# Eight instead of eleven visits of whole-array matmuls between the score slots of an attention batch, on one Trainium2 core

## The chip, the cores and the metric

The kernel is one program on one NeuronCore of a Trainium2 chip, written by hand with one instruction stream and explicit semaphores for each engine: TensorE (PE in the rows, its weight loads PEld), VectorE (DVE), ScalarE (ACT), GpSimd (POOL) and SyncE (SP, which only issues DMAs). The metric is the device time of one execution in microseconds (us), the median of several runs.

## The reference, cut to what matters

Six pre-norm residual stages act on x of 8 batches by 256 tokens by 128 features. The first and the fifth are attention with 16 heads of 8 features each (the fifth takes its keys and values from a context); the change touches only these two. The sixth ends with a router over tokens.

```
x = x + MHA16(layernorm(x))                     # pass 1: per batch b, 16 heads, head size 8
x = x + attention, one head; + FFN; + causal attention, one head     # the middle, not touched
x = x + MHA16(layernorm(x), keys/values = ctx)  # pass 2: per batch, 16 heads
x = x + light_ffn(x) + heavy_ffn(top 128 tokens by a score)
# MHA16: for each head h: P = softmax(q_h k_h^T / sqrt(8)); out_h = P v_h; out = concat(out_h) @ W_out + b
# score: s = x . routing_token, then 49 iterations of a coordinate descent over the 256 tokens of a batch
```

## The kernel before

Both sixteen-head passes run in the same loop (`lo` is 0 for pass 1 and 8 for pass 2, for which batches are numbered 8 to 15). A **step** i of the loop has 16 **score slots**, h = 0 to 15. In slot h, TensorE computes two things side by side in its lower and upper 64 rows: the scores of head h of batch i, transposed, for the softmax (L1172, into one of two buffers s2_ps), and the scores of head h of batch i+1, only for their row maxima (L1181, into one of three buffers s1_ps). Each is two matmuls. In the text S10 is slot 10, and a slot's start is that of its first matmul.

- ScalarE takes each s2_ps through an exponential (`exps`, L537, exps 10 for slot 10). Slot c can't start before exps c-2 is done, because of the two buffers.
- VectorE reduces each s1_ps to row maxima (`row_max`, L809). Slot c can't start before reduction c-3 is done.
- The maxima go by a transpose on TensorE (`max_transpose`, L1166), a copy on ScalarE (L572) and a DMA into the stacked operand that the next step's scores read.

Between slots TensorE makes **visits** to work that uses the whole array: the weighted sum of four heads (`weighted_sum`, L1218, four in a step: after the slots 5, 9, 13 and the next step's 1), the maxima's transposes (after 3 and 10), the transposes of the last batch's output (`u_transpose`, L1229, after 3; `o_transpose`, L1235), its output projection (`out_project`, L1247), and for batch x = i+3 (the one that is **prepared**) the transposes of the normalised x (`xn_transpose`, L1120), the projections of q and k (`qk_project`, L1128, L1132) and of v (`v_project`, L1155). In pass 2 there is also `xr_transpose` (L1241) for the router of batch i-2. Several visits share the buffer prep_ps, and `prep_free` is the wait for the ScalarE copy that empties it.

VectorE also does, at fixed slots: layernorm statistics and application (L775, L778, L786), the softmax division (L818, L820), the residual (L828), and in pass 2, for batch i-2: `z_norm_stats` at slot 3, `z_apply` at slot 7 (L909) and `z_route` (two products with the routing vector, L922, and two scalings, L928; all their operands lie in SBUF). GpSimd in the same steps: after z_apply it adds a bias (L491), and then runs `split`, which cuts q and k of the prepared batch into three bf16 parts in four whole-tile operations (L346, L348, L349, L351).

The order of everything is written out by hand as `if h == ...` lines in one loop for each engine. A batch is prepared in the steps 0 to 6 of pass 1 (in 5 and 6 it is one of the one-head stage, with q alone) and 8 to 12 of pass 2. The router's work runs from step 10 on. So all of it meets in the steps 10, 11 and 12.

Of the kernel before, what the change touches and what calls it, by code (L numbers as in the profile page):

```python
# [35 lines left out]
B, S, D = 8, 256, 128  # L36
# [9 lines left out]
G = 4  # L46
# [28 lines left out]
def build(nc, t):  # L75

    ctx = ExitStack()
    with ctx:
# [184 lines left out]
        def has(n, lo):  # L263

            return lo <= n < lo + B
# [265 lines left out]
        def _(act):  # L531
# [70 lines left out]
            def xrT_copy(b):  # L602
                act.wait_ge(xrT_psum, b + 1)
                act.activation(xrT[:, S * b:S * b + S], prep_ps[:, 0, :], ACT.Copy).then_inc(xrT_ready, 1)
# [8 lines left out]
            def oT_copy(n):  # L613
                act.wait_ge(oT_psum, n + 1)
                if n >= 2:
                    act.wait_ge(y_psum, n - 1)
                act.activation(oT[:, n % 2, :], out_ps[:, 0:S], ACT.Copy).then_inc(oT_ready, 1)
# [38 lines left out]
            for lo in MANY:  # L656
                if lo == B:

                    for i in range(B, 3 * B + 1):
                        expert = i == FFN_STEP  # L660
                        if expert:
                            probT_copy(i - 1)
                            softmax_exps(i)
                            f_xnT_copy()
                            expert_gelus(0, 4)
                            for n in ahead(i, 1):
                                qk_copy(n)
                            expert_gelus(4, 6)
                            for n in ahead(i, 2):
                                xnT_copy(n)  # L670
                            expert_gelus(6, NF)
                        else:
                            if B <= i - 1 < 3 * B:
                                probT_copy(i - 1)
                            if i == B:
                                u_copy(B - 1)
                            for n in ahead(i, 1):
                                qk_copy(n)
                            if i < 3 * B:
                                softmax_exps(i)  # L680
                            for n in ahead(i, 2):
                                xnT_copy(n)
                            if i == B:
                                oT_copy(B - 1)
                ups = 0
                kv_done = 0 if lo == 0 else B

                for i in steps_of(lo):
                    x = prepared(i, lo)
                    for h in range(H):  # L690
                        if has(i, lo):
                            exps(i, h)
                        if i == 2 * B and h in UP_AT:
                            if ups == 0:
                                act.wait_ge(d_in, 96)

                                act.wait_ge(s2_psum, 2 * H * B)
                            hidden(0, ups)
                            ups += 1
                        if h == 1 and has(i - 1, lo):  # L700
                            u_copy(i - 1)
                        if h == 3 and has(i, lo):
                            max_copy(i, 1)
                        if h == 4 and has(i, lo):
                            place_max(i, 1)
                        if h == 3 and x is not None:
                            xnT_copy(x)
                        for _ in range(KV_AT.get(i, ()).count(h)):
                            kv_copy(kv_done)
                            kv_done += 1  # L710
                        if h == 7 and x is not None:
                            qk_copy(x)
                        if (i, h) == (-3, 7):
                            value_biases()
                        if h == 11 and has(i + 1, lo):
                            max_copy(i + 1, 0)
                        if h == 12 and has(i + 1, lo):
                            place_max(i + 1, 0)
                        if h == 11 and has(i - 1, lo):
                            oT_copy(i - 1)  # L720
                        if h == 15 and x is not None and has(i + 3, lo):
                            v_copy(i + 3)
                        if h == 0 and lo == B and has(i - 3, lo):
                            xrT_copy(i - 3 - B)

            def shift_exp(j):
                act.wait_ge(shifted_ready, j + 1)
# [24 lines left out]
        def _(dve):  # L752
# [187 lines left out]
            for lo in MANY:  # L940
# [30 lines left out]
                for i in steps_of(lo):  # L971
                    x = prepared(i, lo)
                    for h in range(H):
# [25 lines left out]
                        if lo == B and has(i - 2, lo):  # L999
                            if h == 3:  # L1000
                                z_norm_stats(i - 2 - B)
                            if h == 7:
                                z_apply(i - 2 - B)
                            if h == 13:
                                z_route(i - 2 - B)

            dve.wait_ge(s_row_psum, 1)
# [104 lines left out]
        def _(pe):  # L1112
# [125 lines left out]
            def xr_transpose(b):  # L1238
                pe.wait_ge(xr_ready, b + 1)
                for k in range(NT):  # L1240
                    i = pe.transpose(prep_ps[:, 0, k * P:(k + 1) * P], xr[:, b % 2, k, :], ident[:, :])  # L1241
                i.then_inc(xrT_psum, 1)
# [87 lines left out]
            for lo in MANY:  # L1330
# [55 lines left out]
                for i in steps_of(lo):  # L1386
# [8 lines left out]
                    for h in range(H):  # L1395
# [16 lines left out]
                            prep_free = (maxT_ready, 2 * i + 2)  # L1412
                        if h == 3 and has(i - 1, lo):
                            u_transpose(i - 1)
                        if h == 4 and x is not None:
                            if prep_free:
                                pe.wait_ge(*prep_free)
                            xn_transpose(x)
                            prep_free = (xnT_ready, x + 1)
                        if h % G == 1 and h >= G and has(i, lo):  # L1420
                            weighted_sum(i, h // G - 1)
                        if h == 7 and x is not None:
                            qk_project(x)
                            prep_free = (qk_ready, 2 * (x + 1))
# [2 lines left out]
                        if (i, h) == (B - 1, 7) and lo == 0:  # L1427
                            pe.wait_ge(*prep_free)
                            fold_matmul(1)
                            prep_free = (bias_folded, 2)  # L1430
                        if h == 11 and has(i - 1, lo):
                            o_transpose(i - 1)
                        if h == 10 and has(i + 1, lo):
                            if prep_free:
# [3 lines left out]
                        for _ in range(KV_AT.get(i, ()).count(h)):  # L1438
                            kv_project(kv_done)
                            kv_done += 1  # L1440
                        if h == 14 and x is not None and x // B != 1:
                            if prep_free:
                                pe.wait_ge(*prep_free)
                            v_project(x)
                            prep_free = (v_ready, v_count(x))
                        if h == 15 and has(i - 1, lo):
                            out_project(i - 1)
                        if h == 15 and lo == B and has(i - 2, lo) and i - 2 < lo + B - 1:
                            if prep_free:
                                pe.wait_ge(*prep_free)  # L1450
                            xr_transpose(i - 2 - B)
                            prep_free = (xrT_ready, i - 2 - B + 1)

            pe.wait_ge(x_ready, 2 * B)
            pe.wait_ge(v_ready, v_count(4 * B - 1))
# [95 lines left out]
```

## Time and profile before

| what | value |
|---|---|
| median of 3 runs | 422.81 us (422.31 to 423.9) |
| profiled execution, its own time | 420.17 us |
| its span, first to last instruction | 418.3 us |
| busy: TensorE / VectorE / ScalarE / GpSimd | 356.9 / 330.1 / 262.0 / 142.1 us |
| mean granted TensorE clock | 0.945 of 2.4 GHz |

The busy times are sums over stages with different limits, so they don't say which engine sets the time of a step; the rows of single steps do.

### The profile page before, as it was taken

The numbers are of one execution on the slowest core, as the hardware profiler recorded it, in microseconds if no ns is written. First come the engines' busy times: TensorE is split into PE (matmuls) and PEld (weight loads), VectorE is DVE, ScalarE is ACT, GpSimd is POOL, SyncE is SP. The second block draws the span as 40 slices with busy tenths as digits, with TensorE's granted clock in tenths as the row PEclk, the third lists the DMA queues.
The fourth block names the chain that finished last, engine by engine and source line by source line (L and its number), as shares of the span: only waits on it lengthen the run. The fifth ranks groups of instructions, "written<-read, shape, count | busy, mean of one in ns | idle before, by whom it ended". The sixth has DMA issues, their size and how long they took to land.

```text
span 418.3 us, 9415 instructions
## 1 busy us (share of the span) xinstructions
PE 356.9 (85%) x3164; PEld 206.4 (49%) x3164; DVE 330.1 (79%) x933; ACT 262.0 (63%) x582; POOL 142.1 (34%) x225
## 2 busy tenths in 40 slices
PE   2788999999999686999976699998998988679793
PEld 1554454544444475389865324454444433337583
DVE  7778889998993458056877597999999993499996
ACT  2246888888888445564544137877778878565431
POOL 8524655454000013011224613445754122411111
PEclk9999999999999889699999759999999999979987
DMA  6432232313600000000001430331132000000003
GB/s 215 114 101 59 79 103 71 79 46 110 171 16 2 0 2 2 0 2 2 1 2 26 103 90 14 76 78 45 35 78 62 18 3 3 0 2 1 0 2 101
DMA packets 35733, 19.98 MB, mean 48 GB/s; under 512 B 4054, under 2 KB 34694, under 8 KB 35686
## 3 DMA queue, kind: packets, MB, share of 16 engines
q1 hardware_dynamic: 34886, 17.81, 16.1%
q10 hardware_dynamic: 608, 1.18, 0.8%
q8 instruction: 26, 0.43, 0.4%
q0 software_dynamic: 192, 0.39, 0.3%
q14 instruction: 21, 0.17, 0.1%
HBM read 5.58 MB, written 1.05 MB: 16 GB/s over the span
## 4 chain that ended last, share of the span: by engine, by line
PE 46%; DVE 32%; ACT 8%; issue 7%; POOL 3%; SPq 2%; DMA 1%; DVEq 0%; ACTq 0%; POOLq 0%
DVE negmax_sb L809 12%; PE pv_ps L1218 11%; PE s_ps L1172 9%; DVE late_sb L1045 6%; PE prep_ps L1128 3%; ACT probT_sb L537 3%; PE s_ps L1317 2%; PE s_ps L1181 2%; PE s_ps L1268 2%; PE prep_ps L1132 2%; PE prep_ps L1155 2%; POOL rstd_sb L449 2%; SPq L409 2%; DVE xn_sb L786 2%; ACT prob_sb L626 2%
## 5 line engine op out<-in xcount | busy, mean ns | idle before, releaser
L809 DVE TENSOR_REDUCE negmax_sb<-s_ps 128x2 bf16<-128x512 f32 x256 | 162.3, 688 | 18.3 <-PE s_ps L1181 18.1
L537 ACT ACTIVATE probT_sb<-s_ps 128x512 f32<-128x512 f32 x256 | 142.0, 596 | 29.9 <-PE s_ps L1172 27.8
L1172 PE MATMUL s_ps<-stack_sb 63*128 63x256 bf16 x512 | 90.3, 276 | 7.1 <-ACT probT_sb L537 3.2
L1181 PE MATMUL s_ps<-stack_sb 62*128 62x256 bf16 x512 | 93.1, 285 | 3.4 <-DMA stack_sb<-parts_sb 3.1
L1218 PE MATMUL pv_ps<-probT_sb,v_aug_sb 128*32 128x256 f32 x1024 | 69.4, 389 | 0.8 <-ACT probT_sb L537 0.8
L1172 PEld LDWEIGHTS s_ps<-stack_sb 63*128 63x128 bf16 x512 | 30.4, 94 | 65.5 <-ACT probT_sb L537 40.2
L447 POOL TENSOR_SCALAR rstd_sb<-mv_sb 128x2 f32<-128x2 f32 x32 | 7.1, 223 | 126.2 <-DVE mv_sb L778 126.1
L1218 PEld LDWEIGHTS pv_ps<-probT_sb,v_aug_sb 128*32 128x32 f32 x1024 | 26.9, 109 | 25.8 <-issue 13.7
L559 ACT ACTIVATE qkf_sb<-prep_ps,b_qkv_sb 128x256 f32<-128x256 f32 x56 | 24.0, 472 | 24.5 <-PE prep_ps L1132 17.2
L1181 PEld LDWEIGHTS s_ps<-stack_sb 62*128 62x128 bf16 x512 | 30.6, 96 | 11.0 <-DVE negmax_sb L809 6.0
L869 DVE SCALAR_TENSOR_TENSOR x_all_sb<-out_ps,den_inv_sb,x_all_sb 128x128 f32<-128x128 f32 x32 | 9.8, 346 | 26.4 <-PE out_ps L1300 26.1
L1256 PE MATMUL s_ps<-xrT_sb,d_w_sb 128*128 128x512 f32 x40 | 23.3, 707 | 4.0 <-ACT late_sb L611 4.0
L786 DVE TENSOR_SCALAR xn_sb<-x_all_sb,mv_sb,rstd_sb 128x128 f32<-128x128 f32 x64 | 22.1, 438 | 5.2 <-POOL rstd_sb L449 4.6
L1045 DVE SCALAR_TENSOR_TENSOR late_sb<-late_sb,level_sb,k_inv_sb 8x256 f32<-8x256 f32 x49 | 24.9, 509 | 1.2 <-ACT late_sb L728 0.4
L449 POOL TENSOR_TENSOR rstd_sb<-rstd_sb,minus_half_sb 128x2 f32<-128x2 f32 x32 | 23.0, 720 | 2.7
L1128 PE MATMUL prep_ps<-xnT_sb,w_att_sb 128*128 128x256 f32 x64 | 22.3, 431 | 1.9 <-ACT xnT_sb L547 0.9
L346 POOL CAST parts_sb<-qkf_sb 128x512 bf16<-128x512 f32 x13 | 7.9, 611 | 38.7 <-ACT qkf_sb L559 35.2
L828 DVE TENSOR_TENSOR x_all_sb<-out_ps,x_all_sb 128x256 f32<-128x256 f32 x16 | 6.7, 418 | 15.7 <-PE out_ps L1247 15.7
L528 POOL TENSOR_TENSOR ctxT_sb<-ctxT_sb,d_b_sb 128x256 f32<-128x256 f32 x8 | 6.2, 780 | 37.4 <-ACT ctxT_sb L734 37.4
L626 ACT ACTIVATE prob_sb<-s_ps,negbias_sb 128x256 f32<-128x256 f32 (+1 forms) x32 | 14.0, 446 | 7.8 <-DVE negbias_sb L859 7.7
L1120 PE MATMUL prep_ps<-ident_sb,xn_sb 128*128 128x128 f32 x30 | 7.0, 319 | 12.5 <-DVE xn_sb L786 10.8
L572 ACT ACTIVATE maxrow_sb<-prep_ps 8x256 bf16<-8x256 bf16 x32 | 11.4, 357 | 9.8 <-PE prep_ps L1166 9.8
(178 smaller groups left out, 660.9 us busy)
## 6 DMA issues: line engine op xcount, KB each, us to landing
stack_sb<-parts_sb SPq DMA_DIRECT2D x186, 64.0 KB, 2.1
x_all_sb<-x SPq DMA_DIRECT2D x4, 256.0 KB, 3.5
ctxT_sb<-ctxT ACTq DMA_DIRECT2D x2, 512.0 KB, 6.3
f_w_sb<-f_w SPq DMA_DIRECT2D x2, 512.0 KB, 3.9
out<-x_all_sb SPq DMA_DIRECT2D x4, 256.0 KB, 2.4
d_w_sb<-d_w SPq DMA_DIRECT2D x2, 320.0 KB, 4.1
w_att_sb<-w_att SPq DMA_DIRECT2D x2, 256.0 KB, 4.0
stack_sb<-maxrow_sb ACTq DMA_DIRECT2D x32, 4.0 KB
```

The costliest lines, as they stand in the source:

```text
L449: pool.tensor_tensor(rstd[:, u, :], rstd[:, u, :], minus_half[:, 0:NT], ALU.pow).then_inc(rstd_ready, 1)
L537: act.activation(probT[:, c % 8], s2_ps[c % 2][:, :, :], ACT.Exp, scale=DH ** -0.5).then_inc(exp_ready, 1)
L559: act.activation(qkf[:, n % 2, a, :], prep_ps[:, a, :], ACT.Identity, bias=b_qkv[:, n // B, a:a + 1]).then_inc(qk_ready, 2 if n // B == 1 ...
L626: act.activation(prob[:, r % 2, k, 0:w], s1_ps[r % 2][:, k, 0:w], ACT.Exp, bias=negbias[:, r % 2, k:k + 1], scale=D ** -0.5, accum_out=den ...
L786: i = dve.tensor_scalar(xn[:, u, k, :], x_all[:, tiles(n).start + k, :], mv[:, u, k, 0:1], rstd[:, u, k:k + 1], ALU.subtract, ALU.mult)
L809: dve.tensor_reduce(negmax[:, n % 2, :, max_column(max_head(h))], s1_ps[c % 3][:, :, :], axis=AX.X, op=ALU.max, negate=True).then_inc(max_ ...
L1045: dve.scalar_tensor_tensor(out=min_junk[:, :], in0=e_row[:, :], scalar=level[:, a:a + 1], in1=k_inv[:, :], op0=ALU.min, op1=ALU.mult, accu ...
L1128: i = pe.matmul(prep_ps[:, 0, :], w_att[:, l, 0, :], xnT[:, u, :], start=True, stop=True)
L1172: i = pe.matmul(s2_ps[c % 2][:, k, :], stack[rows, s3, 1, h // 2, k * P:(k + 1) * P], stack[rows, s3, 0, h // 2, :], start=True, stop=True)
L1181: i = pe.matmul(s1_ps[c % 3][:, k, :], stack[rows, s3, 0, hp, k * P:(k + 1) * P], stack[rows, s3, 1, hp, :], start=True, stop=True)
L1218: i = pe.matmul(pv_ps[0][32 * j:32 * j + 32, g // 2, :], v_cols[:, k, first:first + 32], probT[:, h % 8, k, :], start=(g % 2 == 0 and k == ...
L1256: pe.matmul(up_bank(c), d_w1[:, f, :], xrT[:, 2 * S * q:2 * S * (q + 1)], start=True, stop=True).then_inc(d_h_psum, 1)
```

## The change

It rewrites the `if h == ...` lines. No operation is added, removed or altered in size.

- `xn_transpose` goes from after slot 4 to after the weighted sum that follows slot 5; its copy on ScalarE from after exps 3 to after exps 5.
- `o_transpose` goes from slot 11 to slot 10, ahead of the maxima's transposes.
- `v_project` goes from slot 14 to slot 15, directly ahead of the output projection.
- `xr_transpose` (pass 2) goes from slot 15 to slot 13, behind the weighted sum; its copy from the next step's slot 0 to slot 13.
- `z_route` on VectorE (pass 2) goes from slot 13 to slot 10, since its result must be there for `xr_transpose`.

```diff
 # ScalarE
-                        if h == 3 and x is not None:
+                        if h == 5 and x is not None:
                             xnT_copy(x)
...
+                        if h == 13 and lo == B and has(i - 2, lo) and i - 2 < lo + B - 1:
+                            xrT_copy(i - 2 - B)
...
-                        if h == 0 and lo == B and has(i - 3, lo):
-                            xrT_copy(i - 3 - B)
 # VectorE
-                            if h == 13:
+                            if h == 10:
                                 z_route(i - 2 - B)
 # TensorE
-                        if h == 4 and x is not None:
+                        if h % G == 1 and h >= G and has(i, lo):
+                            weighted_sum(i, h // G - 1)
+                        if h == 5 and x is not None:
...
                             xn_transpose(x)
                             prep_free = (xnT_ready, x + 1)
-                        if h % G == 1 and h >= G and has(i, lo):
-                            weighted_sum(i, h // G - 1)
...
-                        if h == 11 and has(i - 1, lo):
+                        if h == 10 and has(i - 1, lo):
                             o_transpose(i - 1)
...
-                        if h == 14 and x is not None and x // B != 1:
+                        if h == 13 and lo == B and has(i - 2, lo) and i - 2 < lo + B - 1:
+                            if prep_free:
+                                pe.wait_ge(*prep_free)
+                            xr_transpose(i - 2 - B)
+                            prep_free = (xrT_ready, i - 2 - B + 1)
+                        if h == 15 and x is not None and x // B != 1:
...
                             v_project(x)
```

The first place is TensorE in a step of pass 1, around the slots 10 to 12. The four rows L1172, L1181, L1172, L1181 with one pair of buffers are one slot. Before, from the maxima's transposes after slot 10 to the end of slot 12:

```order
L1166 MATMUL prep_ps<-ident_bf_sb,negmax_sb 8x128 x2
L1172 MATMUL s2_ps1<-stack_sb 128x256
L1181 MATMUL s1_ps1<-stack_sb 128x256
L1172 MATMUL s2_ps1<-stack_sb 128x256
L1181 MATMUL s1_ps1<-stack_sb 128x256
L1235 MATMUL out_ps<-ident_sb,o_tok_sb 128x128 x2
L1172 MATMUL s2_ps0<-stack_sb 128x256
L1181 MATMUL s1_ps2<-stack_sb 128x256
L1172 MATMUL s2_ps0<-stack_sb 128x256
L1181 MATMUL s1_ps2<-stack_sb 128x256
```

The same place in the changed kernel, again to the end of slot 12:

```order
L1235 MATMUL out_ps<-ident_sb,o_tok_sb 128x128 x2
L1166 MATMUL prep_ps<-ident_bf_sb,negmax_sb 8x128 x2
L1172 MATMUL s2_ps1<-stack_sb 128x256
L1181 MATMUL s1_ps1<-stack_sb 128x256
L1172 MATMUL s2_ps1<-stack_sb 128x256
L1181 MATMUL s1_ps1<-stack_sb 128x256
L1172 MATMUL s2_ps0<-stack_sb 128x256
L1181 MATMUL s1_ps2<-stack_sb 128x256
L1172 MATMUL s2_ps0<-stack_sb 128x256
L1181 MATMUL s1_ps2<-stack_sb 128x256
```

The transposes of the output have left the place between slot 11 and slot 12. The slots 11, 12 and 13 now follow each other with nothing between them, and the next visit is the weighted sum after slot 13.

The second place is VectorE in a step of pass 2 with router work, from z_apply to the residual. Before:

```order
L909 TENSOR_SCALAR z_sb<-x_all_sb,z_mv_sb,z_rstd_sb 128x128 x2
L809 TENSOR_REDUCE negmax_sb<-s_ps 128x2 x6
L922 SCALAR_TENSOR_TENSOR s_junk_sb,s_tok_sb<-z_sb,route_sb 128x128 x2
L928 TENSOR_SCALAR xr_sb<-z_sb,rnorm_sb 128x128 x2
L809 TENSOR_REDUCE negmax_sb<-s_ps 128x2 x2
L828 TENSOR_TENSOR x_all_sb<-out_ps,x_all_sb 128x256
```

In the changed kernel:

```order
L909 TENSOR_SCALAR z_sb<-x_all_sb,z_mv_sb,z_rstd_sb 128x128 x2
L809 TENSOR_REDUCE negmax_sb<-s_ps 128x2 x3
L922 SCALAR_TENSOR_TENSOR s_junk_sb,s_tok_sb<-z_sb,route_sb 128x128 x2
L928 TENSOR_SCALAR xr_sb<-z_sb,rnorm_sb 128x128 x2
L809 TENSOR_REDUCE negmax_sb<-s_ps 128x2 x5
L828 TENSOR_TENSOR x_all_sb<-out_ps,x_all_sb 128x256
```

The four operations of z_route follow z_apply after three reductions instead of six. GpSimd's order is the same in both kernels.

## Rows read from the trace of the kernel before

**Rows 1.** Busy time by engine in three steps (step 2, step 11, step 13).

```profile
76.43:89.69 13.26, 13.07 (x156) 6.43 (x152) 12.13 (x27) 11.25 (x24) 7.14 (x10) 1.00 0.25 63
289.94:304.83 14.89, 13.63 (x158) 6.50 (x154) 14.77 (x38) 11.45 (x26) 8.70 (x14) 1.00 0.22 55
319.73:332.38 12.65, 11.54 (x148) 5.23 (x144) 12.58 (x32) 10.16 (x22) 3.04 (x7) 1.00 0.19 50
```

The columns are the stretch, its length, the busy time of PE, PEld, DVE, ACT and POOL (with counts), the granted clock, the DMA share and GB/s. Each stretch runs from the start of one copy of uT (L584) on ScalarE to the start of the next, so its length is the step's period.

**Rows 2.** Timeline of TensorE, step 2, slot 4 and the visit after it.

```profile
77.75 0.28 PE L1181 MATMUL s_ps<-stack_sb 62*128 62x256 bf16 x1
...
78.33 0.41 PE L1120 MATMUL prep_ps<-ident_sb,xn_sb 128*128 128x128 f32 x2 [0.19 <-ACT maxrow_sb L572]
```

The columns are start, length, engine, line, operation, tiles, count, and in brackets the idle time before it and what ended that.

**Rows 3.** Timeline of TensorE, step 2, slot 10 to the third weighted sum.

```profile
83.15 0.28 PE L1181 MATMUL s_ps<-stack_sb 62*128 62x256 bf16 x1
...
83.27 0.27 PE L1181 MATMUL s_ps<-stack_sb 62*128 62x256 bf16 x1
83.47 0.28 PE L1166 MATMUL prep_ps<-ident_bf_sb,negmax_sb 128*8 128x128 bf16 x2
...
83.68 0.28 PE L1181 MATMUL s_ps<-stack_sb 62*128 62x256 bf16 x1
...
84.00 0.44 PE L1235 MATMUL out_ps<-ident_sb,o_tok_sb 128*128 128x128 f32 x2
...
84.37 0.28 PE L1181 MATMUL s_ps<-stack_sb 62*128 62x256 bf16 x1
...
84.76 0.28 PE L1181 MATMUL s_ps<-stack_sb 62*128 62x256 bf16 x1
...
85.08 1.07 PE L1218 MATMUL pv_ps<-probT_sb,v_aug_sb 128*32 128x256 f32 x16
```

**Rows 4.** Timeline of ScalarE, step 2: exps 8 to 11.

```profile
82.44 2.26 ACT L537 ACTIVATE probT_sb<-s_ps 128x512 f32<-128x512 f32 x4
```

**Rows 5.** Timeline of VectorE, step 11, from the end of z_apply.

```profile
297.02 3.67 DVE L809 TENSOR_REDUCE negmax_sb<-s_ps 128x2 bf16<-128x512 f32 x6
300.61 0.37 DVE L922 SCALAR_TENSOR_TENSOR s_junk_sb<-z_sb,route_sb 128x128 f32<-128x128 f32 x1
...
301.02 1.19 DVE L922 SCALAR_TENSOR_TENSOR s_junk_sb<-z_sb,route_sb 128x128 f32<-128x128 f32 x1
...
302.15 0.47 DVE L928 TENSOR_SCALAR xr_sb<-z_sb,rnorm_sb 128x128 f32<-128x128 f32 x2
302.54 1.28 DVE L809 TENSOR_REDUCE negmax_sb<-s_ps 128x2 bf16<-128x512 f32 x2
```

**Rows 6.** Timeline of GpSimd over the same stretch.

```profile
297.18 0.73 POOL L491 TENSOR_TENSOR x_all_sb<-x_all_sb,d_b_sb 128x256 f32<-128x256 f32 x1 [0.89 <-DVE z_sb L909]
297.86 0.61 POOL L346 CAST parts_sb<-qkf_sb 128x512 bf16<-128x512 f32 x1
298.55 1.16 POOL L348 TENSOR_TENSOR rest_sb<-qkf_sb,parts_sb 128x512 f32<-128x512 f32 x1
299.67 1.17 POOL L349 TENSOR_TENSOR parts_sb<-qkf_sb,parts_sb 128x512 bf16<-128x512 f32 x1
300.91 1.16 POOL L351 TENSOR_TENSOR parts_sb<-rest_sb,parts_sb 128x512 bf16<-128x512 f32 x1
```

**Rows 7.** All instances of line L922 (duration min/median/max in ns).

```profile
L922 DVE SCALAR_TENSOR_TENSOR s_junk_sb<-z_sb,route_sb x16: 278/332/1192, 285.7 to 366.4; 128x128 f32<-128x128 f32 x16
```

**Rows 8.** Timeline of VectorE, last batch's router work.

```profile
367.08 0.94 DVE L928 TENSOR_SCALAR xr_sb<-z_sb,rnorm_sb 128x128 f32<-128x128 f32 x2 [0.40 <-POOL rnorm_sb L487]
```

**Rows 9.** Timeline of GpSimd at the same time.

```profile
367.01 0.72 POOL L491 TENSOR_TENSOR x_all_sb<-x_all_sb,d_b_sb 128x256 f32<-128x256 f32 x1
```

**Rows 10.** Timeline of VectorE in the coordinate descent.

```profile
394.44 0.98 DVE L1045 SCALAR_TENSOR_TENSOR late_sb<-late_sb,level_sb,k_inv_sb 8x256 f32<-8x256 f32 x1
```

**Rows 11.** Timeline of GpSimd at the same time.

```profile
394.42 1.59 POOL L528 TENSOR_TENSOR ctxT_sb<-ctxT_sb,d_b_sb 128x256 f32<-128x256 f32 x2 [12.67 <-ACT ctxT_sb L734]
```

More of the change, by code:

```diff
@@ L1447, in _ @@
                             out_project(i - 1)
[L1448 to L1452, printed above, removed]
             pe.wait_ge(x_ready, 2 * B)
```

## The prediction, on record before the changed kernel ran

> **What bounds the kernel now.** I first read the busy time by engine in single steps, since the change acts inside the step of the two sixteen-head passes and the page's shares average over everything [rows 1]. There are three kinds of step. In step 2 (pass 1, a batch is prepared) TensorE is busy 13.07 of 13.26 us, VectorE 12.13: TensorE bounds it. In step 11 (pass 2, preparation and router work together) VectorE is busy 14.77 of 14.89 us: VectorE bounds it, and what TensorE saves there is not seen. In step 13 (router work, nothing prepared) VectorE again, 12.58 of 12.65. So the two halves of the change are judged by different engines: the merged visits by TensorE in the steps 0 to 4, 8 and 9 (seven steps; in 5 and 6 there is no v to merge), the move of z_route by VectorE in 10, 11 and 12.
>
> **Merged visits, in a step bound by TensorE.** The timeline of TensorE shows what a visit costs beside its own work. The matmuls of a slot start 0.12 apart (83.15, 83.27), and a visit starts 0.20 after the last of them (83.47) [rows 3]: entering costs about 0.09 more than going on. Three entries fewer: 0.27 us. Leaving a visit is merged away too. No row here shows two such works back to back against one apart; I bound it by 0 and by the entry's 0.09, and take 0.05 each: 0.15. Third, xn_transpose waits today. It starts 0.58 after slot 4 (77.75, 78.33), where a visit otherwise starts 0.32 after its slot (83.15, 83.47), held by the copy of the maxima [rows 2, 3]: 0.26. Behind the weighted sum that copy is long done, so this goes. Together 0.68 us a step.
>
> Against this stands a wait that the old order filled with work. Slot c needs exps c-2. Slot 11 starts at 83.68, slot 13 at 84.76, 1.08 later, and the four exps up to exps 11 end at 82.44 + 2.26 = 84.70, just ahead of it [rows 3, 4]. So 1.08 us is the least from a slot to the second after it: scores, exponential, release. Any visit between them is free up to that. Today o_transpose lies there (0.32 from slot 11 to its start, 0.37 to slot 12) and slot 13 could come 0.23 later, at 0.92: it waits 0.16. After the change only slots lie between 11 and 13, 0.46 of work (two slots of two matmuls 0.12 apart), and slot 13 waits 0.62. That gives back 0.46 of the 0.68. Another 0.07 goes, by my estimate, at slot 5, which now comes right after slot 4 while ScalarE, which had the copy of uT ahead of exps 2 and 3, is still busy. Elsewhere I find no new wait: xn_transpose's copy on ScalarE ends about when the q and k visit begins, with nothing to spare. Net gain: 0.68 - 0.46 - 0.07 = 0.15 us a step, seven times: **-1.05 us**. Bounds: 0 (exits save nothing and a copy is late) and 0.68 (ScalarE doesn't hold slot 13), so -4.8 us at most. I lie near the lower one, because 1.08 is a measured pair and it holds today already.
>
> The Trainium skill, "TensorEngine Tiling (Array Packing)", Key Properties, says that changing the tiling mode drains TensorE. By that rule each removed visit saves a drain, which speaks for the change; the row at 83.47 prices the entering part at 0.09.
>
> **z_route three slots earlier, in a step bound by VectorE.** This is the term that decides. z_route takes from 300.61 to 302.54, 1.93 us, though its first product has a shortest instance of 0.278 us [rows 5, 7]. Its second product takes 1.19: it starts at 301.02, just after GpSimd's L351 (300.91, 1.16), and ends 0.14 after that ends at 302.07; the first one, 0.37, ends 0.15 after L349 ends (300.84) [rows 5, 6]. So VectorE's work with all operands in SBUF stands still until GpSimd's whole-tile operation is over. The scalings L928 do so too: the pair takes 0.94 instead of 0.47 when GpSimd's L491 (367.01, 0.72) is under way [rows 5, 8, 9]. And when GpSimd has two operations back to back (394.42, two in 1.59), VectorE gets its turn between them: its operation of 394.44 takes 0.98, so it ended at 395.42, before they did at 396.01 [rows 10, 11].
>
> Now place it. GpSimd's chain is tied to z_apply: L491 begins 0.16 after z_apply's end (call T = 297.02) because it waits for it, and L346, L348, L349, L351 follow, L348 over T+1.53 to 2.69, L349 to 3.82, L351 from 3.89 to 5.05 [rows 6]. z_route now comes at T+3.59, after six reductions (0.60 each, 3.59 over six). After the change it comes after three, at T+1.80: inside L348 instead of at the end of L349.
> - First product: waits for L348 (T+2.69), ends at 2.84.
> - Second: starts at 2.88 inside L349, which ends at about 3.93 as it let the first go ahead; ends at 4.08.
> - The scalings begin at 4.0 to 4.1, as L351 begins (0.07 behind L349). One of the two lies behind L351, whichever goes first, as the two engines take turns. L351 ends at 5.2 to 5.3. The next reduction starts at T+5.4.
> z_route so costs 3.6 us instead of 1.93: **+1.7 us** a step, in the steps 10, 11, 12, where GpSimd splits a prepared batch: **+5.1 us**. Bounds: if both scalings slip in ahead of L351, they end at 4.4 and the cost is 2.6, +0.7 a step, +2.1 in all; nothing, or a gain of the 0.9 now lost at 301.02, only if the operations don't meet. I take the upper value, since there are two scalings and both would have to win.
>
> The Trainium skill, "SBUF — State Buffer", Who interferes with whom, says that VectorE with two SBUF inputs or in its 2-port mode and GpSimd hold a shared port pair for a whole instruction, and that the later one is blocked fully. By that rule all four operations of z_route are exposed, as above; the trace agrees (1.19 against 0.278 us).
>
> VectorE is the bound there, so all of it shows. TensorE's xr_transpose, now after slot 13, waits for z_route and holds slot 14, but slot 14 needs reduction 11, which VectorE starts only after z_route: it would not come sooner anyway. Slot 15, v and the output projection then end just when the residual wants them. In the steps 13 and 14 GpSimd is idle at that time (3.04 us busy [rows 1]), z_route takes the same earlier or later, and nothing changes. POOL's and SP's queues keep their order, and the split ends 0.2 to 0.3 later with more than a step to spare.
>
> **Sum.** -1.05 + 5.1 = +4.0 us. The profiled execution's own time is 420.17 (span 418.3, 1.9 around it), so 424.2; the median of the runs is 422.81, 2.6 above it, and the forecast for the median is **426.8 us**. What a measurement of this kernel tells from no change is about 0.5%, 2.1 us.
>
> **Rivals.**
> 1. *Two stalls, not three* (0.22): the scalings go ahead of L351. +2.1 - 1.05 = +1.0: 423.9, no change. For it: the requests come within 0.1 us of each other. Against: the pair of 367.08 was stopped by an operation that had begun only 0.07 before.
> 2. *TensorE's gain is larger, and it is faster* (0.10): ScalarE's 1.08 doesn't hold slot 13, or VectorE and ScalarE, which also waited for TensorE, pull the step to about 12.6, as in step 13 [rows 1]: 0.65 a step over seven, -4.6; with two stalls -2.5: 420.3. For it: 13.07 busy of 13.26. Against: exps 11 ended 0.06 before slot 13 already.
> 3. *The operations miss each other, and it is faster* (0.07): GpSimd's split starts later, because q and k are copied later. It decides at L348's start: it would have to be after z_route's end without stalls, T+2.9, instead of T+1.53. Then z_route is 0.9 cheaper than now: -2.7 - 1.05 = -3.8: 419.1. Against: the q and k copies move by little, and L346 doesn't wait for them today, it begins as L491 ends [rows 6].
> 4. *Worse still* (0.06): the longer z_route makes TensorE late for the residual or the copies of prep_ps late for v: 0.7 more a step, 429.
>
> **How the numbers follow.** The forecast has 0.55, from 425 to 428.6. To hold 8 in 10 the range goes down over the two-stall case to 421.8, and up to 428.8, where the exits and slot 5 give nothing back. Slower by over 0.5% (above 424.9): 0.60, from the forecast and rival 4. Within 0.5%: 0.24, rival 1 and parts of 2. Faster (below 420.7): 0.16, from 2 and 3.
>
> **What would show it.** In step 11: three reductions, then two L922 of about 1.05 and 1.2 us and an L928 pair over 1 us; period 16.6 instead of 14.89. In step 2: no idle before L1120; slot 11 to slot 13 1.08 with only slot 12 between; period 13.1. In step 13: 12.65 as before. The prediction is wrong if L928 stays at 0.47 in step 11, or if the period of step 2 falls below 12.9.

## The result and the profile after

The changed kernel takes 427.01 us (median of 8 runs, 425.61 to 429.21), the kernel before 421.14 in the same comparison (8 runs, 419.86 to 423.9): ratio 1.014, 95% interval 1.0102 to 1.0177. It is slower by about 5.9 us. The forecast was 426.8 us, +4.0 over the median known then. The profiled execution is the slowest of the eight (429.21, span 427.4), so its span lies 9.1 us above that of before; the spans of the others are 423.8 to 427.2.

The busy time by step, in the columns of [rows 1], again from one copy of uT to the next: step 3, step 6, the steps 10, 11 and 12, step 13. The stretch that is called step 2 ahead of the result (76.43 to 89.69, and the slots read in it) is step 3 too, since it begins with the third copy of uT and the first one is made in step 1. Nothing hangs on the number: the steps 1 to 4 all take 13.26 us before, and 13.09 or 13.10 after.

```profile
75.06:88.16 13.10, 12.63 (x156) 6.50 (x152) 12.11 (x27) 11.30 (x25) 7.14 (x10) 1.00 0.24 61
...
113.92:126.81 12.89, 12.07 (x146) 5.65 (x142) 11.67 (x25) 10.61 (x22) 0.93 (x2) 1.00 0.01 3
...
273.40:290.95 17.55, 15.00 (x158) 7.51 (x156) 16.46 (x39) 11.87 (x26) 8.76 (x14) 0.90 0.21 53
290.95:309.82 18.87, 16.44 (x158) 7.88 (x156) 17.19 (x39) 11.85 (x25) 9.50 (x16) 0.82 0.19 48
309.82:327.45 17.63, 15.02 (x158) 7.64 (x156) 15.94 (x33) 11.85 (x26) 8.00 (x13) 0.90 0.18 45
327.45:340.34 12.89, 11.52 (x148) 5.33 (x146) 12.51 (x31) 10.35 (x22) 3.04 (x7) 1.00 0.16 40
```

Against before: step 3 fell from 13.26 to 13.10 and step 13 rose from 12.65 to 12.89 [rows 1], and the steps 10, 11 and 12 took 54.05 us where they took 14.44, 14.89 and 14.90. That is 9.8 us more in three steps, against 9.1 in the whole span. In them the granted clock is 0.82 to 0.90, where it was 1.00.

VectorE in step 11, the counterpart of [rows 5]:

```profile
297.59 1.89 DVE L809 TENSOR_REDUCE negmax_sb<-s_ps 128x2 bf16<-128x512 f32 x3
299.39 1.04 DVE L922 SCALAR_TENSOR_TENSOR s_junk_sb<-z_sb,route_sb 128x128 f32<-128x128 f32 x1
...
300.47 1.13 DVE L922 SCALAR_TENSOR_TENSOR s_junk_sb<-z_sb,route_sb 128x128 f32<-128x128 f32 x1
...
301.53 1.43 DVE L928 TENSOR_SCALAR xr_sb<-z_sb,rnorm_sb 128x128 f32<-128x128 f32 x2
302.88 3.08 DVE L809 TENSOR_REDUCE negmax_sb<-s_ps 128x2 bf16<-128x512 f32 x5
306.96 0.43 DVE L828 TENSOR_TENSOR x_all_sb<-out_ps,x_all_sb 128x256 f32<-128x256 f32 x1 [1.00 <-PE out_ps L1247]
```

And GpSimd at the same time, the counterpart of [rows 6]:

```profile
299.12 1.16 POOL L348 TENSOR_TENSOR rest_sb<-qkf_sb,parts_sb 128x512 f32<-128x512 f32 x1
300.24 1.21 POOL L349 TENSOR_TENSOR parts_sb<-qkf_sb,parts_sb 128x512 bf16<-128x512 f32 x1
301.53 1.15 POOL L351 TENSOR_TENSOR parts_sb<-rest_sb,parts_sb 128x512 bf16<-128x512 f32 x1
```

There are three stalls, one behind each whole-tile operation. The first product ends at 300.43, 0.15 after L348 (300.28); the second at 301.60, 0.15 after L349 (301.45); the scalings wait for L351 (302.68). z_route takes 299.39 to 302.88, 3.49 us against 1.93. With these 1.56 us alone on top of 14.89 the period of the step would be 16.45; it is 18.87. The residual (L828) waits 1.00 us for TensorE's output projection, which the forecast did not have.

TensorE in the same step, from the third weighted sum on (slots 14 and 15 start at 303.71 and 304.31):

```profile
300.35 1.07 PE L1218 MATMUL pv_ps<-probT_sb,v_aug_sb 128*32 128x256 f32 x16
303.11 0.66 PE L1241 MATMUL prep_ps<-ident_sb,xr_sb 128*128 128x128 f32 x2 [1.69 <-DVE xr_sb L928]
...
304.85 1.22 PE L1155 MATMUL prep_ps<-w_att_sb,ctxT_sb 128*128 128x128 f32 x4
305.86 1.06 PE L1247 MATMUL out_ps<-w_att_sb,oT_sb 128*128 128x128 f32 x4
...
307.82 1.93 PE L1218 MATMUL pv_ps<-probT_sb,v_aug_sb 128*32 128x256 f32 x16
309.69 0.28 PE L1181 MATMUL s_ps<-stack_sb 62*128 62x256 bf16 x1
```

Stretches of 1.5 us over this place, in the columns of [rows 1] (the granted clock is the third number from the end):

```profile
300.50:302.00 1.50, 0.92 (x16) 0.26 (x8) 1.50 (x3) 0.96 (x2) 1.42 (x2) 1.00 0.01 3
302.00:303.50 1.50, 0.39 (x2) 0.29 (x2) 1.50 (x4) 0.00 (x0) 0.68 (x1) 0.77 0.00 0
303.50:305.00 1.50, 1.50 (x11) 0.46 (x9) 1.50 (x4) 1.04 (x3) 0.00 (x0) 0.50 0.00 0
305.00:306.50 1.50, 1.50 (x7) 1.50 (x8) 0.96 (x2) 0.91 (x2) 0.00 (x0) 0.50 0.16 41
...
309.50:311.00 1.50, 1.50 (x18) 0.82 (x14) 0.85 (x2) 1.18 (x3) 0.53 (x1) 0.95 0.39 98
```

TensorE sits idle 1.69 us for xr, and after that stretch the granted clock is at its lower level, 1.2 of 2.4 GHz, until past 309. The matmuls take longer for it: from v to the output projection takes 1.01 us (304.85, 305.86), and the next weighted sum 1.87 until slot 2 (307.82, 309.69).

In step 3 TensorE from the visit after slot 10 to the projections, the counterpart of [rows 3], and of ScalarE the exponential of slot 11:

```profile
81.86 0.44 PE L1235 MATMUL out_ps<-ident_sb,o_tok_sb 128*128 128x128 f32 x2
82.23 0.28 PE L1166 MATMUL prep_ps<-ident_bf_sb,negmax_sb 128*8 128x128 bf16 x2
82.44 0.28 PE L1181 MATMUL s_ps<-stack_sb 62*128 62x256 bf16 x1
...
83.52 0.28 PE L1172 MATMUL s_ps<-stack_sb 63*128 63x256 bf16 x1 [0.47 <-ACT probT_sb L537]
...
85.38 0.71 PE L1155 MATMUL prep_ps<-w_att_sb,xnT_sb 128*128 128x128 f32 x4
85.93 0.61 PE L1247 MATMUL out_ps<-w_att_sb,oT_sb 128*128 128x128 f32 x4
86.48 0.28 PE L1181 MATMUL s_ps<-stack_sb 62*128 62x256 bf16 x1
```

```profile
82.86 0.60 ACT L537 ACTIVATE probT_sb<-s_ps 128x512 f32<-128x512 f32 x1 [0.30 <-PE s_ps L1172]
```

Slot 11 starts at 82.44 and slot 13 at 83.52: 1.08 us as before, with only slot 12 between them. TensorE sat idle 0.47 us ahead of slot 13, for the exponential of slot 11 that ended at 83.46. v and the output projection now take 0.55 each (85.38, 85.93, 86.48). Before, each stood by itself, and until the next slot (87.05, 88.01) they took 0.65 and 0.64:

```profile
86.40 0.71 PE L1155 MATMUL prep_ps<-w_att_sb,xnT_sb 128*128 128x128 f32 x4
...
87.37 0.71 PE L1247 MATMUL out_ps<-w_att_sb,oT_sb 128*128 128x128 f32 x4
```

### The profile page after: what moved, and what is told of

Read it like the earlier page. It is cut to its first block, busy times and chain, and to the rows that moved or that the text cites. A ratio compares the mean times of both kernels' runs of the same rounds, so it can differ in the third digit from the quotient of the medians.

```text
span 427.4 us, 9415 instructions
## 1 busy us (share of the span) xinstructions
PE 362.8 (85%) x3164; PEld 213.9 (50%) x3164; DVE 335.2 (78%) x933; ACT 264.4 (62%) x582; POOL 142.6 (33%) x225
## 3 DMA queue, kind: packets, MB, share of 16 engines
HBM read 5.58 MB, written 1.05 MB: 16 GB/s over the span
## 4 chain that ended last, share of the span: by engine, by line
PE 53%; DVE 29%; ACT 7%; issue 5%; POOL 2%; SPq 2%; DMA 1%; DVEq 0%; ACTq 0%; POOLq 0%
PE pv_ps L1218 12%; PE s_ps L1172 11%; DVE negmax_sb L809 10%; DVE late_sb L1045 6%; PE prep_ps L1128 3%; PE s_ps L1181 3%; PE s_ps L1268 3%; ACT probT_sb L537 2%; PE prep_ps L1155 2%; PE out_ps L1247 2%; PE prep_ps L1132 2%; PE out_ps L1300 2%; PE s_ps L1317 2%; SPq L409 2%; PE s_ps L1283 2%
## 5 line engine op out<-in xcount | busy, mean ns | idle before, releaser
L1172 PE MATMUL s_ps<-stack_sb 63*128 63x256 bf16 x512 | 90.5, 281 | 12.7 <-ACT probT_sb L537 7.8
L1181 PE MATMUL s_ps<-stack_sb 62*128 62x256 bf16 x512 | 92.6, 290 | 3.7 <-DMA stack_sb<-parts_sb 3.1
L1218 PE MATMUL pv_ps<-probT_sb,v_aug_sb 128*32 128x256 f32 x1024 | 71.5, 398 | 1.1 <-ACT probT_sb L537 1.1
L1172 PEld LDWEIGHTS s_ps<-stack_sb 63*128 63x128 bf16 x512 | 33.0, 95 | 66.5 <-ACT probT_sb L537 40.2
L1181 PEld LDWEIGHTS s_ps<-stack_sb 62*128 62x128 bf16 x512 | 32.9, 97 | 12.2 <-DVE negmax_sb L809 6.3
L828 DVE TENSOR_TENSOR x_all_sb<-out_ps,x_all_sb 128x256 f32<-128x256 f32 x16 | 6.8, 423 | 19.4 <-PE out_ps L1247 19.4
L346 POOL CAST parts_sb<-qkf_sb 128x512 bf16<-128x512 f32 x13 | 8.0, 612 | 37.6 <-ACT qkf_sb L559 34.1
L611 ACT ACTIVATE late_sb<-s_ps,d_b_sb 128x512 f32<-128x512 f32 x20 | 13.4, 690 | 5.9 <-PE s_ps L1256 5.7
```

The source lines that it names most:

```text
L1172: i = pe.matmul(s2_ps[c % 2][:, k, :], stack[rows, s3, 1, h // 2, k * P:(k + 1) * P], stack[rows, s3, 0, h // 2, :], start=True, stop=True)
L1181: i = pe.matmul(s1_ps[c % 3][:, k, :], stack[rows, s3, 0, hp, k * P:(k + 1) * P], stack[rows, s3, 1, hp, :], start=True, stop=True)
L1218: i = pe.matmul(pv_ps[0][32 * j:32 * j + 32, g // 2, :], v_cols[:, k, first:first + 32], probT[:, h % 8, k, :], start=(g % 2 == 0 and k == ...
```

## Experiments

Three theories are tested: **A**, z_route at slot 10 runs into GpSimd's split, and the stalls are the loss. **B**, the merged visits themselves cost. **C**, TensorE's wait and the lower clock after it cost as well, beyond the stalls. Ratios are to the kernel before, on the same chip; times in us of experiments that ran on different chips (1 to 4, 5 to 8, 9 and 10) compare less closely than their ratios. The periods are from one copy of uT to the next.

### 1. The merged visits alone

```diff
 # against the changed kernel
-                            if h == 10:
+                            if h == 13:
                                 z_route(i - 2 - B)
 # xr_transpose back to slot 15, behind out_project; its copy back to the next slot 0
```

> The merged visits alone: xn_transpose, o_transpose and v_project stand where the change puts them, but z_route is at slot 13, xr_transpose at slot 15 and its copy at the next slot 0, as before. Theory (GpSimd blocks z_route, and that is the whole loss): the steps 10 to 12 go back to 14.9 us each with L922 near 0.37 and 1.19 us, the steps of pass 1 stay at 13.1 as in the changed kernel (13.26 before), the steps 5, 6, 13 and 14 keep their 0.25 us more; in all -1 to +0.5 us against before. Rival (merging the visits is itself the loss): 3 us or more over before.

Ratio 0.9907 (0.9864 to 0.995), 418.13 us. The steps 10 to 12 take 14.44, 14.90 and 14.89 us, as before (14.44, 14.89, 14.90). B falls: without the router's move the rest is a gain. It is larger than expected. The first copy of uT is at 47.58 us, not 49.91: a head start of 2.3 us ahead of step 1, which nothing in the prediction had. The steps 5 and 6 keep their 0.25 and 0.29 us more, but 13 and 14 don't, against the expectation: they take 12.68 and 12.66, where the changed kernel has 12.89.

### 2 and 3. z_route early alone, and the whole router move alone

```diff
 # both, against the kernel before
-                            if h == 13:
+                            if h == 10:
                                 z_route(i - 2 - B)
 # the second one also moves xr_transpose and its copy to slot 13
```

> The kernel before with one line changed: z_route at slot 10 instead of 13; xr_transpose stays at slot 15. Theory (GpSimd blocks z_route): L922 near 1.04 and 1.13 us and the L928 pair near 1.4 in the steps 10 to 12, z_route 3.5 us instead of 1.93, period near 16.4, granted clock 1.00 since TensorE has no visit that waits for z_route; +4.7 us against before. Rival (TensorE's wait at xr_transpose behind slot 13, and the lower clock after it, make the loss): near 0.

> The router's part of the change alone: z_route at slot 10, xr_transpose and its copy at slot 13; every other visit as before. Theory: the stalls as in the changed kernel, and on top TensorE waits 1.7 us for z_route behind the weighted sum, the granted clock falls in these steps, and the period is 17.2 to 18; +7 to +9 us against before. If TensorE's wait costs nothing of its own: +4.7, as with z_route alone.

Ratios 1.0292 (1.0243 to 1.0341) and 1.0265 (1.023 to 1.03). Step 11 with z_route alone moved, and VectorE in it:

```profile
294.25:311.95 17.70, 14.82 (x158) 7.31 (x156) 16.21 (x37) 11.52 (x25) 8.19 (x13) 0.90 0.17 43
```

```profile
302.29 1.04 DVE L922 SCALAR_TENSOR_TENSOR s_junk_sb<-z_sb,route_sb 128x128 f32<-128x128 f32 x1
...
303.38 1.12 DVE L922 SCALAR_TENSOR_TENSOR s_junk_sb<-z_sb,route_sb 128x128 f32<-128x128 f32 x1
...
304.44 1.43 DVE L928 TENSOR_SCALAR xr_sb<-z_sb,rnorm_sb 128x128 f32<-128x128 f32 x2
305.79 0.69 DVE L809 TENSOR_REDUCE negmax_sb<-s_ps 128x2 bf16<-128x512 f32 x1
```

The stalls are as A has them. The expected period (16.4) and clock (1.00) are both missed: the clock is 0.90 here too, and the two kernels hardly differ, at 433.61 and 432.38 us. So the visit that waits for z_route is not what idles TensorE. Slot 14 needs reduction 11, which starts only at 305.79:

```profile
306.62 0.27 PE L1172 MATMUL s_ps<-stack_sb 63*128 63x256 bf16 x1 [2.66 <-DVE negmax_sb L809]
```

TensorE has nothing to do for 2.7 us here, and with xr_transpose at slot 13 it waits 2.05 us for xr instead (experiment 3, same step). The whole router move costs 11.5 us, over the expected 7 to 9, and the one line of z_route alone 12.7 (433.61 against 420.90).

### 4. GpSimd behind z_route

```diff
 # against the changed kernel, GpSimd
-                pool.wait_ge(z_ready, b + 1)
+                pool.wait_ge(xr_ready, b + 1)
                 x2 = x_all[:, last_tiles(b), :]
```

> The changed kernel with one wait of GpSimd changed: the light bias (L491) and with it the split behind it wait for the end of z_route instead of the end of z_apply, so they can't run beside z_route. Theory (GpSimd blocks z_route): L922 0.28 us twice and the L928 pair 0.48, z_route 0.85 us, the steps 10 to 12 near 13.8 us with the clock at 1.00; about 9 us under the changed kernel and 3 under before. Rival (z_route is slow at that place for a reason of its own, or the later split holds the next batch): no more than 2 us under the changed kernel.

Ratio 0.9896 (0.9854 to 0.9938), 416.06 us: 11 under the changed kernel (10 by the ratios). VectorE in step 11:

```profile
294.27 0.29 DVE L922 SCALAR_TENSOR_TENSOR s_junk_sb<-z_sb,route_sb 128x128 f32<-128x128 f32 x1
...
294.60 0.29 DVE L922 SCALAR_TENSOR_TENSOR s_junk_sb<-z_sb,route_sb 128x128 f32<-128x128 f32 x1
...
294.82 0.48 DVE L928 TENSOR_SCALAR xr_sb<-z_sb,rnorm_sb 128x128 f32<-128x128 f32 x2
295.21 0.69 DVE L809 TENSOR_REDUCE negmax_sb<-s_ps 128x2 bf16<-128x512 f32 x1
```

z_route takes 0.94 us at the same slot, so the place is not slow of its own; the overlap with GpSimd was the cause. The period is 14.28 with the clock at 1.00, not the expected 13.8; what holds the step there is not shown. It is also below before's 14.89, in which one of the stalls had been all the time.

### 5. And o_transpose back at slot 11

```diff
 # against experiment 4
-                        if h == 10 and has(i - 1, lo):
+                        if h == 11 and has(i - 1, lo):
                             o_transpose(i - 1)
```

> The kernel with GpSimd behind z_route, and o_transpose back at slot 11. Theory (without a visit between slot 11 and slot 13, slot 13 waits for exps 11, so that merge gives back more than it saves): slot 11 to slot 13 stays at 1.08 us with o_transpose inside it, the period of the steps 1 to 4 falls from 13.09 to about 12.75, the steps 5, 6, 13 and 14 go back to 12.65 or less; 2.5 to 4 us under the kernel with GpSimd behind z_route. Rival (each merged visit is a gain): period 13.2, 1 us or more over it.

Ratio 0.9792 (0.976 to 0.9824), **412.12 us, the fastest of all by its median** (its interval overlaps that of experiment 10). TensorE around the slots 11 to 13:

```profile
79.75 0.28 PE L1181 MATMUL s_ps<-stack_sb 62*128 62x256 bf16 x1
...
80.07 0.44 PE L1235 MATMUL out_ps<-ident_sb,o_tok_sb 128*128 128x128 f32 x2
80.44 0.28 PE L1181 MATMUL s_ps<-stack_sb 62*128 62x256 bf16 x1
...
80.83 0.28 PE L1181 MATMUL s_ps<-stack_sb 62*128 62x256 bf16 x1
```

Slot 11 to slot 13 is 1.08 us once more, now with the transposes inside. The period of the steps 1 to 4 is 12.72 against 13.09 in experiment 4, and the steps 5, 6, 13 and 14 are at 12.31, 12.51, 12.59 and 12.59. One of the three merges thus cost 0.37 us in each of the steps 1 to 4.

### 6 and 7. z_route directly behind z_apply

```diff
 # against the kernel before (6); 7 is the changed kernel with this and o_transpose at slot 11
-                            if h == 13:
+                            if h == 7:
                                 z_route(i - 2 - B)
 # and GpSimd waits for xr_ready, as in experiment 4
```

> The kernel before with z_route directly behind z_apply at slot 7, and GpSimd's light bias and split waiting for the end of z_route. Theory: z_route takes 0.85 us instead of 1.93 in the steps 10 to 12, which VectorE bounds: their period 13.8, or up to 14.3 where TensorE takes over as the bound; 2 to 3.3 us under before. Rival (the later split or TensorE's order holds the step): 1 us or less.

> The changed kernel with z_route directly behind z_apply at slot 7, GpSimd waiting for its end, and o_transpose back at slot 11. Theory: as with o_transpose back and z_route at slot 10, within 0.5 us, since the place of z_route doesn't matter once GpSimd is out of its way; steps 10 to 12 near 13.9; 412 to 414 us. Rival (xr_transpose waited for z_route at slot 10 even without the stalls): 1 us or more under it.

Both expectations fall. Experiment 6 is slower than before, 1.0114 (1.0069 to 1.0159), with 15.52, 15.44 and 15.44 us in the steps 10 to 12 and 13.3 in 13 and 14; experiment 7 is at 0.9874 (0.9845 to 0.9904), 3 us over experiment 5. z_route itself is short (297.41 to 298.36). But TensorE stops after slot 10 (297.75):

```profile
298.07 0.27 PE L1166 MATMUL prep_ps<-ident_bf_sb,negmax_sb 128*8 128x128 bf16 x2
299.19 0.27 PE L1172 MATMUL s_ps<-stack_sb 63*128 63x256 bf16 x1 [0.85 <-DVE negmax_sb L809]
```

z_apply and z_route in one piece keep VectorE from a reduction for 1.6 us (296.78 to 298.36), and slot 11 waits for reduction 8. So the place of z_route matters even with GpSimd out of its way, which the expectation of experiment 7 had denied.

### 8. v_project late alone

```diff
 # against the kernel before, TensorE
-                        if h == 14 and x is not None and x // B != 1:
+                        if h == 15 and x is not None and x // B != 1:
```

> The kernel before with one line changed: v_project at slot 15, ahead of the output projection, on TensorE. Theory: two of the effects come from it. Ahead of the first slots it no longer makes TensorE wait for the copies of q and k before the context projections: the first copy of uT comes 1 to 2.3 us earlier. And the two projections together cost 0.19 us less in each step of pass 1 with a v, period 13.1. In all 2 to 3 us under before, if pass 2's router visit at slot 15, which then waits for the copy of v, is covered by VectorE. Rival (the head start comes from xn_transpose's later place): first copy of uT as before, 1 us or less.

Ratio 0.9916 (0.9881 to 0.9951), 418.64 us. The period of the steps 1 to 4 is 12.96 instead of 13.26, a gain of 0.30 where 0.19 was expected. The part before step 1 shows too. Before, TensorE stood at v_project until ScalarE had copied q and k:

```profile
17.12 1.23 PE L1155 MATMUL prep_ps<-w_att_sb,xnT_sb 128*128 128x128 f32 x4 [0.93 <-ACT qkf_sb L559]
18.14 1.06 PE L1144 MATMUL s_ps<-ctxT_sb,w_att_sb 128*128 128x256 f32 x2
```

With v_project behind the context projections (here the kernel of experiment 1) those start at once:

```profile
16.23 1.06 PE L1144 MATMUL s_ps<-ctxT_sb,w_att_sb 128*128 128x256 f32 x2
```

In experiment 8 the first scores start at 20.9 instead of 22.1. Its first copy of uT is only 0.3 earlier (49.61), because this execution had the clock at its lower level for about 3 us from 37.5 on; the changed kernel's had that too (0.50 from 37.0 to 39.5), and experiment 1's did not. So 1.2 of the 2.3 us come from v_project. The rest comes with the move of xn_transpose, the one thing that experiment 10 has beyond experiment 8 (first copy of uT at 47.48). The trace of before shows its wait in step 0, for VectorE's layernorm:

```profile
38.66 0.41 PE L1120 MATMUL prep_ps<-ident_sb,xn_sb 128*128 128x128 f32 x2 [0.71 <-DVE xn_sb L786]
```

Behind the weighted sum it has no such wait in experiment 10.

### 9. Work for TensorE in the idle stretch

```diff
 # against the changed kernel, ahead of xr_transpose at slot 13
+                            if x is not None:
+                                for _ in range(3):
+                                    pe.matmul(prep_ps[:, 1, :], w_att[:, 3, 1, :], ctxT[:, 0:S], start=True, stop=True)
                             xr_transpose(i - 2 - B)
```

> The changed kernel with three more matmuls of 128x256 (into the half of prep_ps that nobody reads, their result unused) ahead of xr_transpose in the steps 10 to 12, where TensorE now sits idle for 1.69 us until z_route ends. They take about 1.6 us at full clock. Theory (the idle stretch lets the granted clock fall to 0.50, and that costs 1 to 2.5 us a step beyond the stalls): clock 1.00 in these steps, periods 16.0 to 16.6 instead of 17.6 to 18.9, and 3 to 5 us under the changed kernel although TensorE does more. Rival (the periods come from the stalls and the order alone): no change or up to 0.5 us more.

Ratio 1.0045 (1.0015 to 1.0075), 423.84 us: 3.2 under the changed kernel (4.0 by the ratios), with more work. Step 11, and TensorE at the place:

```profile
288.37:304.84 16.47, 15.15 (x164) 7.72 (x162) 16.34 (x39) 11.87 (x26) 8.75 (x14) 1.00 0.20 50
```

```profile
298.77 1.56 PE L1446 MATMUL prep_ps<-ctxT_sb,w_att_sb 128*128 128x256 f32 x6
300.44 0.44 PE L1241 MATMUL prep_ps<-ident_sb,xr_sb 128*128 128x128 f32 x2
```

The stalls are the same (L922 1.04 and 1.13, the slower L928 of the pair 1.24), and the three steps take 16.44, 16.47 and 16.46 us with the clock at 1.00. C holds. This execution also splits the loss: with the clock held up the three steps cost 49.37 - 44.23 = 5.1 us more than before, and the lower clock with what follows from it the other 4.7 of the profiled 9.8.

### 10. Two merges only

```diff
 # against experiment 1: o_transpose back at slot 11
-                        if h == 10 and has(i - 1, lo):
+                        if h == 11 and has(i - 1, lo):
                             o_transpose(i - 1)
```

> The merged visits alone with the router's work as before, and o_transpose back at slot 11: of the change only xn_transpose behind the weighted sum and v_project ahead of the output projection are left. Theory: periods 12.72 in the steps 1 to 4, 12.3 to 12.5 in 5 and 6, 14.9 in 10 to 12, 12.65 in 13 and 14; first copy of uT 2 us earlier than before; 414 to 415.5 us, about 2 over the kernel that has GpSimd behind z_route too. Rival (o_transpose's merge pays where VectorE is the bound): 418 or more.

Ratio 0.982 (0.9762 to 0.9878), 413.76 us. The periods are 12.72 in the steps 1 to 4, 12.30 and 12.51 in 5 and 6, 14.45, 14.88 and 14.89 in 10 to 12, 12.66 and 12.58 in 13 and 14. They are as expected but for step 10, which was at 14.44 before too, and the time lies 0.2 us under the expected range. Merging xn_transpose with the weighted sum and v with the output projection is worth 1.8%, and needs neither the router's move nor GpSimd's.

## Why the prediction was right, and where it was not

**z_route into GpSimd's split: right, in mechanism and size.** Forecast were stalls behind L348, L349 and L351, 1.05 and 1.2 us for the products and over 1 us for the pair, z_route 3.6 us, +1.7 a step and +5.1 in all. Measured were 1.04, 1.13, 1.43 and 3.49 us, and with the clock held up +5.1. That the last agrees to the tenth is partly chance: z_route grew by 1.56 a step, and the steps 11 and 12 by 1.6, but step 10 by 2.0. Experiment 4 removes the overlap and with it the loss. The doubtful choice, that one of the two scalings would lose to L351, came out as taken: rival 1 is out in every execution with z_route at slot 10 in this order.

**"Slot 14 would not come sooner anyway", and "slot 15, v and the output projection then end just when the residual wants them": the first half right, the second wrong.** What I left out is the state in which the stall leaves TensorE. It idles 1.7 us, the granted clock is at 0.50 for the next 6 us, and v, the output projection and the next weighted sum take 1.0, 1.0 and 1.9 us instead of 0.55, 0.55 and 1.0. The residual waits 1.00 for it. Rival 4 had its place (TensorE late for the residual) at 0.7 a step, though not the reason. It cost 4.7 us in the profiled execution, 1.6 a step. What it cost in the other seven no trace shows.

**Merged visits in pass 1: right for the steps 1 to 4 and 9.** The forecast was 0.15 a step and a period of 13.1; measured 13.09. The mechanism holds: slot 11 to slot 13 stayed at 1.08 with nothing but slot 12 between them, and the wait ahead of xn_transpose is gone. The terms are right only together. One merge at a time, the experiments give:

| merge | forecast, us a step | measured, steps 1 to 4 |
|---|---|---|
| v_project with the output projection | -0.14 (entry 0.09, exit 0.05) | -0.30 (experiment 8) |
| xn_transpose behind the weighted sum | -0.33 (entry, exit, wait 0.26, less 0.07 at slot 5) | -0.24 (experiment 10 against 8) |
| o_transpose ahead of the maxima | +0.32 (0.46 given back, less entry and exit) | +0.37 (experiment 1 against 10) |

The exits were not 0.05 each, but 0.19 for v with the output projection (0.55 + 0.55 against 0.65 + 0.64) and none that shows for o_transpose (0.37 to the maxima, as it was to a slot). The entry is nearer 0.08 by the rows it was read from (0.20 against 0.12). The sum also counted the steps 0 and 8, in which no batch before has an output to transpose or project, so two of the merges do not take place there.

**"In the steps 13 and 14 nothing changes", and nothing in 5 and 6: wrong.** They took 0.24 to 0.30 more. I had counted slot 13's wait only where a batch is prepared. But the output's transposes leave slot 11 in every step, and in these the forecast set nothing against it. With o_transpose back they are at their old times within 0.01 us, or under them (experiments 5 and 10). In 13 and 14 it needs z_route at slot 10 as well: with z_route at slot 13 they stay within 0.07 of before (experiment 1), and why it takes both is not shown. With 7 and 15 (+0.20, +0.55) all this came to 1.8 us. Of step 15's 0.55, the router's move brings 0.35 by itself (experiment 3: 11.80 against 11.45); its cause stays open.

**The part before step 1: missed.** The forecast gave each step from 0 on the 0.15 of a full one, and nothing to what lies ahead of them. v_project's move also acts in the lead-in, where TensorE stood at it for a copy and the context projections behind it waited, and xn_transpose's in step 0, where it waited 0.71 us for the layernorm: 2.3 us gained together (experiments 1, 8 and 10), 1.0 in the profiled execution, which had the lower clock near 38.

So the median is within 0.2 us of the forecast by luck as well as by the mechanism. Against the kernel before in the same comparison the loss is 5.9 and not 4.0, and in the profiled execution it is 9.1: 9.8 in the steps 10 to 12 and 1.8 in 5 to 7 and 13 to 15, less 1.0 for the head start, 0.8 in the steps 1 to 4 and 9, and 0.7 between the passes and behind them. What was left out has both signs: the clock and slot 13 cost more, the head start gave more. Rival 2 is out with o_transpose at slot 10, since slot 13 waits; rival 3 too, since L346 began as L491 ended, as before.

## What to carry to other kernels

Before moving an operation of VectorE whose operands all lie in SBUF, lay GpSimd's timeline beside its new place, since it can wait for every whole-tile operation it meets; ordering the two by one wait was worth 10 to 11 us here, where the three merges together were worth 0.17 a step. Count a gap between visits by the least time from a slot to the second after it (1.08 us): a visit inside it is nearly free, and moving it into another visit leaves the gap empty. Of the three merges, the two that left this gap alone gave 0.54 a step. And price a stall of the engine that feeds TensorE with TensorE's clock after it, not by its length alone.

## What the runs showed of the hardware

With all operands in SBUF, the operations of VectorE took strict turns with GpSimd's back-to-back ones: each product ended 0.15 us after the one that had held it up, and the next operation waited again (1.04, 1.13 and 1.23 us, within 0.02, in the changed kernel and in the experiments 2, 3 and 9, against 0.28 to 0.29 us each in experiment 4). The Trainium skill, "SBUF — State Buffer", Who interferes with whom, has the later of the two fully blocked for the whole instruction; the trace agrees, for products with two SBUF inputs and for the scalings with one.

The granted clock went from 1.00 to 0.50 during an idle stretch of 1.7 us of TensorE in the changed kernel (step 11) and stayed there for some 6 us in which TensorE was busy throughout. In the experiments 2 and 3 (idle 2.66 and 2.05 us) it fell only 0.9 and 1.7 us after TensorE had gone to work again, at 307.5 in both. Three useless matmuls in the gap of the changed kernel (six in the trace, 1.56 us) kept it at 1.00 and made the kernel 3.2 us faster. The 0.85 us for which TensorE idled in experiment 6 (step 11) did not bring it down.
